# Edge stage of a graph kernel: TensorE issues the edge encoding of the next turn ahead of the aggregate of this one

### Which function is being tuned?

```python
h = (x @ W.T).reshape(n, H, D)                       # 6250 nodes, 8 heads of 32
alpha = einsum('ehd,hd->eh', h[src], a_src) + einsum('ehd,hd->eh', h[dst], a_dst)
enc = relu(edge_attr @ edge_W.T + edge_b).reshape(-1, H, D)
alpha = alpha + sum(enc * h[dst], axis=-1)           # per edge and head
alpha = where(alpha >= 0, alpha, 0.2 * alpha)
attn = segment_softmax(alpha, dst)
out = segment_sum(h[src] * attn[..., None], dst)     # the aggregate
```

### Which lines change?

The encoding is cut out of `score` into a function of its own. It is issued for turn 0 ahead of the loop, and in turn tau for turn tau + 1, behind the spreading of this turn and the sums of a window (`add_src`) and ahead of the softmax's small operations, the aggregate and the head sums. The encoding's waits stay the same.

```diff
-                def score(d):
-                    u, v = d % RL, d % 2
+                def encode(d):
                     pe.wait_ge(feat_in[d // 2 % RP], 16 * (d // 2 // RP + 1))
                     wait(pe, enc_made, d)
                     for c in range(2):
                         last = PE.matmul(ps_f[:, c, :], w_rows[:, c * P:(c + 1) * P], feat[:, d // 2 % RP, d % 2, :], start=True, stop=True)
                     last.then_inc(enc_done, 1)
+
+                def spread_out(d):
+                    u, v = d % RL, d % 2
                     pe.wait_ge(hot_made, d + 1)
                     pe.wait_ge(table_in[u], 32 * (d // RL + 1))
...
+                encode(0)
                 for tau in range(D + LAG + 1):
                     w, k = win(tau)
                     if tau < D:
-                        score(tau)
+                        spread_out(tau)
                     if k == 0 and w > 0:
                         if w <= NW:
                             add_src(w - 1)
+                    if tau + 1 < D:
+                        encode(tau + 1)
                     if k == 1 and 0 < w <= NW:
```

### What does the profiler show before the change?

The page is one execution under the profiler, slowest core; times in us unless marked ns, Lnnn a source line. Parts: engine busy times, 40 slices in busy tenths (PEclk is TensorE's granted clock), DMA queues, the critical chain, the costliest instruction groups (busy, mean ns, idle before and its releaser), DMA issues. The chain is left out here.

```text
span 4273.2 us, 77423 instructions
## 1 busy us (share of the span) xinstructions
PE 3533.3 (83%) x21968; PEld 1715.3 (40%) x21968; DVE 2805.1 (66%) x5889; ACT 2167.6 (51%) x5719; POOL 2092.9 (49%) x1875
## 2 busy tenths in 40 slices
PE   5478868886887877777777778877779999999999
PEld 3334422322333333333333333333346666666666
DVE  6468843334899899899999998899863333333333
ACT  3444435552566666666666666666633333333332
POOL 3168875554677777777777777777500000000000
PEclk8689989997899899999999999999857999999999
DMA  5544455555677677777777777777521000000000
GB/s 170 155 140 141 137 178 179 190 193 166 194 208 213 201 212 209 205 208 211 207 212 205 212 209 207 206 212 207 155 62 69 9 1 9 9 9 0 9 9 9
DMA packets 374814, 612.51 MB, mean 143 GB/s; under 512 B 83710, under 2 KB 245757, under 8 KB 374188
## 3 DMA queue, kind: packets, MB, share of 16 engines
q1 hardware_dynamic: 273150, 337.61, 25.1%
q0 software_dynamic: 94176, 259.39, 22.2%
q10 hardware_dynamic: 7104, 11.01, 0.8%
HBM read 513.83 MB, written 93.84 MB: 142 GB/s over the span
## 5 line engine op out<-in xcount | busy, mean ns | idle before, releaser
L1594 POOL DMA_INDIRECT s_rows<-scratch_src_rows,s_idx_w x1404 | 1519.4, 1082 | 549.4 <-issue 423.1
L1687 ACT ACTIVATE s_enc<-s_ps_f 128x1024 f32<-128x1024 f32 x456 | 465.9, 1022 | 599.3 <-PE s_ps_f L1607 597.2
L1759 DVE SCALAR_TENSOR_TENSOR s_enc<-s_enc,s_a_dst,s_ps_d 128x512 f32<-128x512 f32 x912 | 638.4, 741 | 126.4 <-ACT s_enc L1687 94.8
L2206 DVE SCALAR_TENSOR_TENSOR kx_y_all<-e_ps_o,kx_gate,kx_y_all 128x256 f32 (+1 forms) x392 | 173.5, 480 | 683.9 <-PE e_ps_o L2261 683.9
L1650 PE MATMUL s_ps_a<-s_rows,s_hot_e 128*64 128x264 f32 x3648 | 569.8, 433 | 50.8 <-DVE s_rows L1841 44.3
L1841 DVE TENSOR_TENSOR s_rows<-s_rows,s_a_w 128x1024 f32<-128x1024 f32 x456 | 552.0, 1211 | 4.4 <-ACT s_a_w L1715 4.4
L1632 PE MATMUL s_ps_s<-s_enc,s_head_sum 128*32 128x256 f32 x3648 | 311.2, 412 | 256.0 <-DVE s_enc L1759 194.2
L1728 ACT ACTIVATE s_hot_e<-k_iota_row,s_rel_w 128x64 f32<-128x64 f32 x1824 | 484.6, 338 | 9.7 <-PE s_ps_a L1650 9.6
L1835 DVE TENSOR_TENSOR ke_sums<-s_ps_a,ke_sums 128x264 f32 x912 | 384.4, 421 | 66.7 <-issue 38.4
L2220 ACT ACTIVATE ke_sums<-e_ps,kx_b,kx_g 128x448 f32<-128x448 f32 x224 | 162.3, 725 | 512.4 <-PE e_ps L2240 512.4
L2240 PE MATMUL e_ps<-kx_xT,ke_sums 128*128 (+1 forms) x896 | 347.6, 541 | 6.2 <-PEq L180 6.2
(11 more groups left out here) (276 smaller groups left out, 4688.1 us busy)
## 6 DMA issues: line engine op xcount, KB each, us to landing
s_table<-scratch_dst_parts SPq DMA_DIRECT2D x912, 96.0 KB
s_relb<-scratch_rel_rows SPq DMA_DIRECT2D x228, 256.0 KB
s_rows<-scratch_pre_rows SPq DMA_DIRECT2D x105, 528.0 KB
scratch_pre_rows<-m_rows SPq DMA_DIRECT2D x57, 528.0 KB
scratch_pre_rows<-n_rows SPq DMA_DIRECT2D x48, 528.0 KB
s_rows<-scratch_src_rows,s_idx_w POOLq DMA_INDIRECT x1404
s_feat<-scratch_step_parts SPq DMA_DIRECT2D x228, 54.0 KB
s_pen_w<-scratch_pen_rows SPq DMA_DIRECT2D x228, 48.1 KB
```

Source lines behind the costliest of these rows:

```text
L1594: pool.indirect_dma_start(out=rows[:, d % R, m, :], out_offset=None, in_=scr["src_table"], in_offset=bass.IndirectOffsetOnAxis(ap=idx_w[:, ...
L1687: A.activation(enc[:, tau % 2], ps_f[:], ACT.Relu).then_inc(enc_made, 1)
L1759: V.scalar_tensor_tensor(out=enc[:, d % 2, c, :], in0=enc[:, d % 2, c, :], scalar=a_dst[:, c:c + 1], in1=ps_d[:, c, :], op0=ALU.add, op1=A ...
```

### What were the times without the change?

| | |
|---|---|
| time, median of 3 runs | 4292.28 us (4268.72 to 4300.16) |
| the profiled execution | 4275.03 us, span 4273.2 us |
| busy share of the span | PE 83%, VectorE 66%, ScalarE 51%, GpSimd 49% |
| busy in the 500 us from 2000 us on (edge stage) | PE 396.90, VectorE 455.03, ScalarE 330.02, GpSimd 377.45 us; granted clock 0.96 |
| gathers of the stage (L1594) | 1404, 1519.4 us busy, mean 1082 ns; idle before them 549.4 us, of it "issue" 423.1 |
| ReLU of the encoding (L1687) | 456, mean 1022 ns |
| encoding on TensorE (L1607) | 912 matmuls, 287.9 us, mean 396 ns |

### What did the forecast say?

The prediction took the edge stage's loop of TensorE, ScalarE and VectorE, VectorE fullest; 94.8 us of waiting less about 42 leaves 53, perhaps 10 more and 10 less, sum 50: from 4292 to 4242 us, range 4195 to 4285.

### Did it help?

Slower: a run takes 2.2% more time than it did.

The changed kernel took 4388.64 us (median of 10, 4357.62 to 4396.61), the kernel before 4288.25 us (median of 10, 4265.18 to 4302.01). The ratio is 1.0224, with a 95% interval of 1.0188 to 1.0259: about 96 us slower by this ratio (the medians are 100 us apart). The profiled execution took 4363.56 us, its span is 4361.8 us.

A forecast was written before the change was run, and what follows sets the result against it.

The forecast's parts named there:

- The encoding leaves the stretch between head sums and product, and an ordinary turn gets shorter: Edge stage: encoding's 0.60 us and 0.41 us of issue leave that stretch, ReLU runs a turn early, cutting VectorE's 94.8 us wait.
- the 0.41 us "of issue": Edge stage, TensorE: issue time of the encoding, counted beside its 0.60 us as leaving the stretch between head sums and product.
- Once a window ScalarE is late through its own work, so about 42 us of that wait stays: Edge stage: ScalarE reaches the ReLU late, VectorE still waits 0.73 us; over 57 windows about 42 us, leaving 53 us.
- In front of the aggregate TensorE mostly waits for VectorE anyway; in the late turns the encoding holds the aggregate, for perhaps 10 us: Edge stage, TensorE: the moved encoding fills waiting time; in late turns it waits for the ReLU, perhaps 10 us less gain.
- GpSimd does not cap a gain of this size, since it waits 100.4 us in the stage: Edge stage, GpSimd: its 100.4 us of waiting for rows to come free leave room for the 50 us gain.
- gathers can stretch beside a denser VectorE: Edge stage, GpSimd: its gathers can stretch a little beside a denser VectorE; no size given.
- The strongest way to the other side: 0.2 us of waiting in most turns, near 4380 us: Edge stage: encoding waits for this turn's ReLU ahead of the aggregate, 456 turns; slower by over 1% had chance 0.06.

### Why was the prediction wrong?

The forecast was 50 us faster, at 4242 us; the kernel became 2.2% slower, at 4388.64 against 4288.25 us. **The main cause is TensorE's clock.** Once a window, in its fifth turn of eight, ScalarE is late with the ReLU, and the moved encoding makes TensorE stand idle for it, 1.57 us at a time and 87.4 us over the stage; the granted clock falls from 2.4 to 1.2 GHz and stays there for 10 us of a window of 37. The mean clock in the stage went from 0.96 to 0.78. The fifth and the sixth turn, which lie in those 10 us, grew from 4.33 and 3.81 us to 5.26 and 5.39 us, and no other turn grew. With that idle time filled with matmuls of no use, and nothing else changed, they took 4.38 and 3.39 us, and the kernel took 0.9968 of the time of before (0.9928 to 1.0008) in place of 1.0224; with the encoding put behind the aggregate in that one turn of eight, 0.9973.

Point by point:

- *The encoding leaves the stretch between head sums and product, and an ordinary turn gets shorter.* Right in two turns of eight. At full clock the sixth and the seventh turn took 3.39 us each against 3.81 and 3.82 us, and VectorE's wait for the ReLU fell from 94.8 to 41.7 us. One term was misread: the 0.41 us "of issue" in front of the encoding are idle time of the weight load. TensorE's matmuls had none there: in the kernel before the head sums run from 2426.89 us until the encoding begins at 2427.47:

```profile
2426.89 0.64 PE L1632 MATMUL s_ps_s<-s_enc,s_head_sum 128*32 128x256 f32 x8 [0.64 <-DVE s_enc L1759]
```

- *Once a window ScalarE is late through its own work, so about 42 us of that wait stays.* Right, 41.7 us.
- *In front of the aggregate TensorE mostly waits for VectorE anyway; in the late turns the encoding holds the aggregate, for perhaps 10 us.* This step failed. The late turn had been found and its 0.73 us on VectorE had been read, but the wait was priced as a delay alone, and the clock stood in no term. The aggregate, ready at 2399.93 us in the window read, started at 2401.70 behind the encoding, and the price is what TensorE does after the pause: a fifth and a sixth turn of 5.26 and 5.39 us, where the same order at full clock took 4.34 and 3.39 us (with matmuls of no use in the idle stretches and three gathers in a turn in place of four). That is 2.9 us a window, some 160 us over 56 windows by this estimate, which eats what the other turns gain and leaves a window of 37.55 us in place of 35.76. On the clock the Trainium skill, "TensorE: Matmul & The Clock Gate", section "Part 1: The HAM clock gate", says that "the default state is throttled, and activity releases the throttle"; the trace agrees that the low clock stands behind idle time, with 0.51 of full clock behind 1.5 us of nothing, and shows that it rose again only after 10.2 us, of which TensorE was busy for 10.14. That TensorE mostly waits in front of the aggregate was not so either: in the kernel before it stood idle there for 50.8 us in all, 44.3 of them for VectorE, which is 0.1 us a turn (in front of the head sums it waited 194.2 us for VectorE's product):

```profile
L1650 PE MATMUL s_ps_a<-s_rows,s_hot_e 128*64 128x264 f32 x3648 | 569.8, 433 | 50.8 <-DVE s_rows L1841 44.3
```

- *GpSimd does not cap a gain of this size, since it waits 100.4 us in the stage.* This step failed too, and would have spoilt the forecast without the first. With matmuls of no use in this idle stretch and in the one ahead of the wait for the window's ends, the clock is back at 0.95, and the time is 0.9976 of before (0.9937 to 1.0015): no gain. The forecast had said that gathers can stretch beside a denser VectorE, and put it at nothing; a gather took 1158 ns there in place of 1087, so the slack was gone: GpSimd was in gathers, or in the 0.30 us between two, for 1387 of 1400 us, and ScalarE waited 268.3 us of them for rows. With three gathers in a turn in place of four, and those stretches filled, the kernel took 0.9745; the old order with three gathers took 1.0017.
- *The strongest way to the other side: 0.2 us of waiting in most turns, near 4380 us.* The time is nearly that, by luck: the way is not, since TensorE waits for the ReLU in one turn of eight, and the rest is the clock.

Why a gather takes longer, the traces show in good part. Between 1600 and 3000 us, the gathers that start while VectorE weighs gathered rows (L1841 before, an operation of 1.21 us) take 1385 ns in the mean in the kernel before, 1500 ns in the changed one and 1580 ns with both stretches filled; all others take 950, 948 and 956 ns. They are as many in each, 305 of 964, 299 of 918 and 310 of 956, but they start earlier in the weighing: 0.53, 0.61 and 0.66 us of it are still to run, and such a gather lasts about 0.9 us longer than that. No run varied this alone. The second low stretch in a window, behind the wait for the window's ends, is not where the changed kernel lost its time: its first two turns took 5.17 and 4.41 us, against 5.17 and 4.43 before. Open is what the old order would take with the clock kept up throughout, and so how much of the 0.9745 is the new order's; 0.85 us a window, in the sixth and seventh turns, are.

### What carries over to other kernels?

Before moving an instruction forward on an engine that runs in order, look for the one turn in the pattern in which its input is late, and price not only the delay but, on TensorE, the clock behind it: here one idle stretch of 1.57 us in 37 us turned a change that shortens two turns into a loss of 2.2%. If the early place is wanted, leave out that turn, or give TensorE something to do in it. And an engine's waiting time is slack only as long as its instructions keep their length: with the clock kept up some hundred microseconds of it (1404 gathers, 71 ns more each) went into gathers that became 7% longer.

### What did the runs show of the hardware?

- Behind 1.5 us in which TensorE did nothing its granted clock went from 1.00 to 0.51 for 10.2 us, while it was busy for 10.14 us of them; behind the other idle stretch of the window it was low for 3.5 us. In the kernel before, idle stretches of 1.22 us were followed by a fall in some windows only (at 2406.3 us, not at 2442.8 us).
- Seven 128x128 f32 matmuls of the identity in the idle stretch held the granted clock of the fifth and sixth turns at 0.98 and 1.00 in the mean, in place of 0.51 and 0.53, and with two such fills and fewer gathers the granted clock was 1.00 over 1400 us.
- The length of a gather on GpSimd is not fixed: 1068 to 1174 ns in the mean over the kernels run here, and it goes with what VectorE does beside it. Of the 274 gathers over 1 us in the changed kernel between 1600 and 3000 us, 273 started while VectorE weighed rows, an operation on two operands in SBUF; the 275 that started during VectorE's product, which has one of its operands in PSUM, took 948 ns. Two gathers of the window read above, the second started in the weighing:

```profile
2402.30 0.95 POOL L1594 DMA_INDIRECT s_rows<-scratch_src_rows,s_idx_w  x1 [0.30 <-issue]
...
2403.48 1.22 DVE L1846 TENSOR_TENSOR s_rows<-s_rows,s_a_w 128x1024 f32<-128x1024 f32 x1
2403.55 1.96 POOL L1594 DMA_INDIRECT s_rows<-scratch_src_rows,s_idx_w  x1 [0.30 <-issue]
```
